# Tile 1's query/key groups on tile 0's weights, in an attention and feed-forward layer

**Trace summary.** One profiled execution on the slowest core, in us unless ns is written; L12 is line 12 of the kernel. 1 busy time (PEld: TensorE's weight loads), 2 busy tenths in 40 slices (PEclk: granted clock), 3 DMA queues, 4 the chain that ended last, 5 costly groups with the idle time before them and its releaser, 6 DMA issues.

```text
span 1600.3 us, 24657 instructions; the slowest of 8 cores (1594.4 to 1600.3 us)
## 1 busy us (share of the span) xinstructions
PE 1552.9 (97%) x9200; PEld 745.4 (47%) x9200; DVE 624.3 (39%) x1037; ACT 505.0 (32%) x721; POOL 220.3 (14%) x412
## 2 busy tenths in 40 slices
PE   6789999999999999999999999999999999999998
PEld 2444445544454444544445444554445544455443
DVE  0742316522264233632246322562226623265113
ACT  2532234422343223332234322433224432343110
POOL 5112220021100111011110111101111011110000
PEclk9789999999999999999999999999999999999999
DMA  9999995299833998249881698727986289727551
GB/s 157 207 150 186 180 159 97 54 164 157 140 73 70 178 155 137 62 87 173 153 137 38 120 172 143 119 54 126 173 138 110 61 137 166 127 50 123 90 93 53
DMA packets 83636, 198.89 MB, mean 124 GB/s; under 512 B 11712, under 2 KB 20032, under 8 KB 83520
## 3 DMA queue, kind: packets, MB, share of 16 engines
q0 software_dynamic: 64896, 161.51, 64.5%
q1 hardware_dynamic: 18624, 35.81, 6.2%
HBM read 325.19 MB, written 16.78 MB: 214 GB/s over the span
## 4 chain that ended last, share of the span: by engine, by line
PE 93%; DMA 2%; DVE 2%; ACT 1%; issue 1%; POOL 0%; DVEq 0%; ACTq 0%; POOLq 0%
PE sc L456 41%; PE dn L365 21%; PE dn L416 7%; PE dn L278 6%; PE pvb L278 6%; PE dn L285 3%; PE pvb L285 2%; PE sc L326 2%; PE sc L278 2%; PE pvb L345 1%; DMA wv<-wv_d 1%; DMA gu<-wgu_d 1%; ACT y_fm L599 1%; PE pvb L392 1%; PE sc L285 1%
## 5 line engine op out<-in xcount | busy, mean ns | idle before, releaser
L456 PE MATMUL sc<-y_fm,gu 128*128 128x512 bf16 (+2 forms) x2800 | 617.9, 377 | 2.8 <-DMA gu<-wgu_d 2.8
L456 PEld LDWEIGHTS sc<-y_fm,gu 128*128 128x128 bf16 x2800 | 272.4, 98 | 328.8 <-issue 5.4
L806 DVE TENSOR_TENSOR h_sb<-pt,sc 128x512 bf16<-128x512 bf16 x191 | 131.1, 687 | 652.6 <-PE sc L456 603.0
L365 PE MATMUL dn<-wd,h_sb 128*128 128x512 bf16 x1536 | 346.2, 379 | 2.9 <-ACT y_fm L599 2.9
L625 ACT ACTIVATE pt<-sc,consts 128x512 bf16<-128x512 f32 x191 | 131.4, 689 | 310.8 <-PE sc L456 310.7
L365 PEld LDWEIGHTS dn<-wd,h_sb 128*128 128x128 bf16 x1536 | 144.2, 98 | 171.1 <-issue 4.9
L928 POOL DMA_DIRECT2D gu<-wgu_d x174 | 92.0, 529 | 677.8 <-PE sc L456 644.4
L590 ACT ACTIVATE pt<-sc,consts 128x1024 f16<-128x1024 f32 x112 | 129.9, 1205 | 169.3 <-PE sc L326 169.1
L416 PE MATMUL dn<-wo,attn_fm 128*128 128x512 f16 x512 | 117.5, 383 | 1.3 <-ACT attn_fm L595 1.3
L918 POOL DMA_DIRECT2D qk<-wqk_d x112 | 59.8, 538 | 350.6 <-PE sc L278 226.8
L787 DVE SCALAR_TENSOR_TENSOR r<-dn,consts,y_tm 128x512 f32<-128x512 f32 x64 | 48.0, 751 | 129.0 <-PE dn L365 129.0
(11 more groups left out here) (122 smaller groups left out, 1124.1 us busy)
## 6 DMA issues: line engine op xcount, KB each, us to landing
gu<-wgu_d POOLq DMA_DIRECT2D x174, 512.0 KB, 7.2
qk<-wqk_d POOLq DMA_DIRECT2D x112, 256.0 KB, 7.4
out_tm<-r SPq DMA_DIRECT2D x32, 512.0 KB, 2.6
rotb<-qraw SPq DMA_DIRECT2D x232, 64.0 KB, 5.8
x<-x_fm POOLq DMA_DIRECT2D x16, 512.0 KB, 13.9
xt<-x_tm POOLq DMA_DIRECT2D x30, 256.0 KB, 7.1
wd<-wgu_d POOLq DMA_DIRECT2D x12, 512.0 KB, 12.9
wd<-wd_d POOLq DMA_DIRECT2D x24, 256.0 KB, 9.8
```

What stands on the lines that cost most here:

```text
L365: mm = e.matmul(out=bank(D_BANK[p]), lhsT=h_sb[:, hc * TILE + w * 128:hc * TILE + (w + 1) * 128], rhs=wd[:, hc * 1024 + half * 512:hc * 10 ...
L456: mm = e.matmul(out=bank(b0 + part)[:, w0 * 128:w1 * 128], lhsT=wt[:, part * 1024 + dc * 128:part * 1024 + (dc + 1) * 128], rhs=y_fm[:, dc ...
L806: e.tensor_tensor(out=h_sb[:, hc * TILE:(hc + 1) * TILE], in0=a_sb[hc % 2], in1=bank(gu_bank(t, hc) + 1), op=ALU.mult).then_inc(G["h"], 1)
```

**Starting point.**

- median of 3 runs: 1603.2 us
- profiled execution: 1601.83 us
- its span (slowest core): 1600.3 us
- TensorE busy: 1552.9 us (97%)
- VectorE, ScalarE busy: 624.3, 505.0 us
- written by DMA: 198.89 MB, mean 124 GB/s

**Computes.**

```
qkv = x @ W_qkv                              # x: 16 x 2048 x 1024
q, k, v = split(qkv)                         # 16 heads of 64
q, k = rotary(q * 64**-0.5), rotary(k)       # windows of 128; each sees itself and the one before
p = softmax(where(mask, -max, q @ k.T))
x = layernorm(x + (p @ v) @ W_out)
h = silu(x @ w_gate.T / 127) * (x @ w_up.T / 127)     # hidden 3072, integer weights
x = layernorm(x + h @ w_down.T / 127)
```

**Change tried.** Tile 1's query/key groups read the same sixteen places as tile 0's, so the loads into the ring for tile 1 are gone. Tile 0's attention by token and two of its buffers of probabilities move from the hidden state's place to the down weights' place (columns 18 to 24 of 24), so gate/up weights 9 to 11 are loaded once these are read, and the loads into the gate/up ring wait until the weights in it are used. Tile 1's input is issued after two of the eight pieces of the output weights, ahead of the other six. Tile 0's groups 12 to 15 are spread over pairs 1 to 3; tile 1's groups 0 to 2 follow pairs 5 to 7, groups 3 to 9 stand in the output projection, 10 to 15 among gate/up blocks 0 to 5, and the values among every second block from 8. The rotations of tile 1 follow the normalised windows on VectorE. The down weights are loaded two after each of the first twelve blocks.

```diff
-LEAD_1 = 3
-SLOT_1 = {(22 * k) // 20: LEAD_1 + k for k in range(NQKV - LEAD_1)}
+SLOT_1 = {hc: 10 + hc for hc in range(6)}
+SLOT_1.update({8 + 2 * k: 16 + k for k in range(8)})
+AMONG_0 = {0: [(0, 10), (0, 11)], 1: [(0, 12)], 2: [(0, 13)], 3: [(0, 14), (0, 15)], 5: [(1, 0)], 6: [(1, 1)], 7: [(1, 2)]}
+FREE_1 = [2, 2, 7, 8, 9, 10, 13, 14]
...
-WD_AFTER = {5: (0, 2), 6: (2, 4), 7: (4, 6), 8: (6, 8), 9: (8, 10), 10: (10, 13), 11: (13, 16)}
-WD_AFTER.update({12 + i: (16 + i, 17 + i) for i in range(8)})
+WD_AFTER = {hc: (2 * hc, 2 * hc + 2) for hc in range(12)}
...
-        attn0 = [h16[:, i * 1024:(i + 1) * 1024] for i in range(WPT)]
+        wd16 = wd.ap().bitcast(F16)
+        attn0 = [wd16[:, (20 + i) * 1024:(21 + i) * 1024] for i in range(WPT)]
...
@@ TensorE, qkv(t, i)
-                    if t == 0:
+                    if t < 2:
                         wt = q0_home[i]
                         e.wait_ge(q0_ld[i], 16)
...
@@ TensorE, tile 0
-                if p < 3:
-                    qkv(0, 10 + 2 * p)
-                    qkv(0, 11 + 2 * p)
+                for t, i in AMONG_0.get(p, []):
+                    qkv(t, i)
             transp(0, 0)
             pv(0, 7)
+            qkv(1, 3)
             outp(0, 0)
             transp(0, 1)
-            qkv(1, 0)
+            qkv(1, 4)
             outp(0, 1)
             transp(0, 2)
             y_transp(0, 0)
+            qkv(1, 5)
             outp(0, 2)
             transp(0, 3)
             y_transp(0, 1)
-            qkv(1, 1)
+            qkv(1, 6)
             outp(0, 3)
             y_transp(0, 2)
-            qkv(1, 2)
+            qkv(1, 7)
+            qkv(1, 8)
             y_transp(0, 3)
+            qkv(1, 9)
...
@@ VectorE, tile 0's pairs and projection
-                if 1 <= p <= 3:
-                    rope_cos(0, 4 + p)
-                if 2 <= p <= 5:
-                    rope_sin(0, 2 + p)
+                if p == 1:
+                    rope_cos(0, 5)
+                if p == 2:
+                    rope_sin(0, 4)
+                    rope_sin(0, 5)
+                if p == 3:
+                    rope_cos(0, 6)
+                if p == 4:
+                    rope_sin(0, 6)
+                    rope_cos(0, 7)
+                if p == 5:
+                    rope_sin(0, 7)
...
                 y_norm(0, w)
-            rope_cos(1, 0)
-            rope_sin(1, 0)
+                rope_cos(1, w)
+                if w < 3:
+                    rope_sin(1, w)
...
@@ GpSimd, issue of loads
             for dc in range(DC):
+                if dc == 2:
+                    e.wait_ge(G["qk_mm"], 16)
+                    x16_load(1, 0)
+                    x16_load(1, 1)
                 e.dma_start(out=wo[:, dc * 1024:(dc + 1) * 1024], in_=wo_d[dc]).then_inc(G["wo"], 16)
-            e.wait_ge(G["qk_mm"], 16)
-            x16_load(1, 0)
-            x16_load(1, 1)
-            for i in range(3):
-                qk_load(1, i)
-            g0_loads(0, 3)
-            qk_load(1, 3)
-            g0_loads(3, 5)
-            qk_load(1, 4)
-            g0_loads(5, 8)
-            qk_load(1, 5)
-            g0_loads(8, 10)
+            g0_loads(0, 9)
+            e.wait_ge(G["pv_mm"], 8)
+            g0_loads(9, 10)
+            e.wait_ge(G["t_mm"], 4)
+            g0_loads(10, 12)
             for hc in range(HC):
-                if slot_of(0).get(hc, NQKV) + 3 < 16:
-                    qk_load(1, slot_of(0)[hc] + 3)
-                if hc < 2:
-                    g0_loads(10 + hc, 11 + hc)
-                elif hc < 5:
-                    gu_load(10 + hc)
+                for i in range(*WD_AFTER.get(hc, (0, 0))):
+                    wd_load(i)
+                if hc in (4, 5):
+                    e.wait_ge(G["qk_mm"], 30 if hc == 4 else 32)
+                    gu_load(8 + hc)
+                elif hc == 6:
+                    gu_load(14)
                 elif hc >= 12 and hc + 3 < HC:
                     gu_load(hc + 3)
```

More of the change, by code:

```diff
@@ L41 @@
 EPS = 1e-5
-WD_AFTER = {5: (0, 2), 6: (2, 4), 7: (4, 6), 8: (6, 8), 9: (8, 10), 10: (10, 13), 11: (13, 16)}
-WD_AFTER.update({12 + i: (16 + i, 17 + i) for i in range(8)})
+WD_AFTER = {hc: (2 * hc, 2 * hc + 2) for hc in range(12)}
 QKV_BANK = [0, 1, 2, 3] + [(4, 6, 7, 5)[i % 4] for i in range(20)]
-QKV_BANK_1 = [0, 1, 2] + [(4, 6, 7, 5)[i % 4] for i in range(21)]
+QKV_BANK_1 = [6, 7, 6, 0, 4, 0, 4, 0, 4] + [(6, 7, 5, 4)[i % 4] for i in range(15)]
 QK_BANK_0 = [4, 5, 6, 7, 4, 5, 6, 7] + [6, 7] * 4
@@ L203, in build_core_program, with raw_of, rot_of, rot_done @@
         spare += [r2[i // 2].ap().bitcast(F16)[:, (i % 2) * 1024:(i % 2 + 1) * 1024] for i in range(4)]
-        raw_of = lambda t, j: qraw[j % 2].ap() if t or j < 2 else spare[2 * j - 4]
-        rot_of = lambda t, j: rotb[j % 2].ap() if t or j < 2 else spare[2 * j - 3]
-        attn0 = [h16[:, i * 1024:(i + 1) * 1024] for i in range(WPT)]
-        pt_of = lambda t, u: h16[:, (2 + u % 4) * 1024:(3 + u % 4) * 1024] if t == 0 and u % 4 >= 2 else pt[u % 2].ap()
-        attn0_w = h16[:, 0:4096].rearrange("p (w c) -> p w c", w=WPT)
+        def raw_of(t, j):
+            if t == 0 and j >= 2:
+                return spare[2 * j - 4]
+            return spare[2 * j + 4] if t == 1 and j in (2, 3) else qraw[j % 2].ap()
+        def rot_of(t, j):
+            if t == 0 and j >= 2:
+                return spare[2 * j - 3]
+            return spare[2 * j + 5] if t == 1 and j in (2, 3) else rotb[j % 2].ap()
+        def rot_done(t, j):
+            if t == 0:
+                return rot0[j], 64
+            if t == 1:
+                return (rot0[j], 128) if j in (2, 3) else (rot[j % 2], 64 * (1 if j < 2 else j // 2))
+            return rot[j % 2], 64 * (3 + 4 * (t - 2) + j // 2 + 1)
+        wd16 = wd.ap().bitcast(F16)
+        attn0 = [wd16[:, (20 + i) * 1024:(21 + i) * 1024] for i in range(WPT)]
+        pt_of = lambda t, u: wd16[:, (16 + u % 4) * 1024:(17 + u % 4) * 1024] if t == 0 and u % 4 >= 2 else pt[u % 2].ap()
+        attn0_w = wd16[:, 20480:24576].rearrange("p (w c) -> p w c", w=WPT)
         gx_home = [x16.ap().bitcast(BF16)[:, i * 2048:(i + 1) * 2048] for i in range(2)]
@@ L261, in qkv @@
                         e.wait_ge(G["qk_ev"], i - 3 if i < 8 else i - 1)
-                elif t == 1 and i >= 7 or t > 1 and PLACE[i] >= 8:
+                elif t == 1 and i < 12:
+                    if i in (3, 4):
+                        e.wait_ge(G["exp"] if i == 3 else G["nrm"], 15 if i == 3 else 8)
+                    elif i < 9:
+                        e.wait_ge(G["qk_ev"], 15 + i if i < 3 else 16 + i - 1)
+                    elif i < 11:
+                        e.wait_ge(G["r1"], i - 2)
+                    else:
+                        e.wait_ge(G["ty_ev"], 4)
+                elif t == 1 or PLACE[i] >= 8:
                     last = i - 4 if t == 1 else ORDER[PLACE[i] - 4]
@@ L273, in qkv @@
                     else:
-                        n = 16 * (t - 1) + i
+                        n = 16 * (t - 2) + i
                         wt = qk[n % 3]
@@ L403, in outp @@
                         if w == 0:
-                            e.wait_ge(G["qk_ev"], 16)
+                            e.wait_ge(G["qk_ev"], 18 + half)
                         else:
@@ L572, in qkv_out @@
                     if i % 2 == 0 and t:
-                        e.wait_ge(G["rope"], 8 * t + j - 1)
+                        e.wait_ge(G["rope"], 8 * t + j - 1 if t > 1 else FREE_1[j])
                     e.copy(out=raw_of(t, j)[:, (i % 2) * 512:(i % 2 + 1) * 512], in_=src).then_inc(G["qk_ev"], 1)
@@ L638, in on_scalar @@
                 exp(0, 2 * p + 1)
-                if p < 3:
-                    qkv_out(0, 10 + 2 * p)
-                    qkv_out(0, 11 + 2 * p)
+                for t, i in AMONG_0.get(p, []):
+                    qkv_out(t, i)
             t_out(0, 0)
+            qkv_out(1, 3)
             t_out(0, 1)
-            qkv_out(1, 0)
+            qkv_out(1, 4)
             rstd_1(0, 0)
@@ L647, in on_scalar @@
             ty_out(0, 0)
+            qkv_out(1, 5)
             rstd_1(0, 1)
@@ L650, in on_scalar @@
             ty_out(0, 1)
-            qkv_out(1, 1)
+            qkv_out(1, 6)
             rstd_1(0, 2)
             ty_out(0, 2)
-            qkv_out(1, 2)
+            qkv_out(1, 7)
+            qkv_out(1, 8)
             rstd_1(0, 3)
             ty_out(0, 3)
+            qkv_out(1, 9)
             for hc in range(HC):
@@ L717, in rope_sin @@
                 rb = rot_of(t, j).rearrange("p (c n) -> p c n", c=2)
[L718 to L721, removed]
+                e.wait_ge(*rot_done(t, j))
                 e.tensor_tensor(out=rb, in0=rb, in1=sinb, op=ALU.mult).then_inc(G["rope_s"], 1)
@@ L814, in rope_among @@
             def rope_among(t, hc):
+                if t == 1 and hc == 1:
+                    rope_sin(1, 3)
+                    rope_cos(1, 4)
+                if t == 1 and hc == 2:
+                    rope_sin(1, 4)
```

(36 more changed lines are left out.)

**Forecast.** TensorE was taken as the bound, busy 1552.9 of 1600.3 us. Gate/up starting near 116 instead of 112.4 us and taking 107 rather than 122 us gave 11 us gained: 1592 us, range 1586 to 1600.

**Effect.** About level: a run takes 0.39% less time than it did.

The changed kernel takes 1596.95 us at the median of 6 runs, against 1603.79 us for the kernel before in the same sessions: 0.9961 of its time (95% interval 0.9947 to 0.9975), a gain of some 6 us, of 4.0 to 8.5 us by the interval.

A forecast was written before the change was run, and what follows sets the result against it.

The forecast's parts named there:

- The forecast had 11 us: Whole of tile 0: it was to end near 223 instead of 234.4 us, 11 us gained.
- The dropped reload: Tile 1's query/key weights are no longer loaded again; nothing waited for that load, so nothing was counted for it.
- Gate/up, forecast 122 to 107 us: Tile 0's gate/up: 24 x 3.45 + 14 x 1.73 = 107 us rather than 122, partly by less clock loss.
- The attention, forecast to end about 2 us sooner: Tile 0's attention: TensorE was to reach the output projection about 2 us sooner.
- two waits of 4.90 and 4.20 us for rotated queries: Tile 0's attention: these TensorE waits were to be replaced by a stall of 4 to 5 us at pair 5.
- one of 4 to 5 us for tile 1's input: Pair 5 of tile 0's attention: input issued about 63 us, landing near 72, TensorE stalled 4 to 5 us.
- some 9 us off a landing time of 16.6 to 20.3 us: Load of tile 1's input: six output weights, 1.5 MB, come later, some 9 us at 170 GB/s.
- The projection, forecast to grow by some 5 to 6 us: Tile 0's output projection: three rotations of about 2 us between windows add some 6 us to VectorE's chain.
- The way to no gain: Pair 5: input still takes 20 us, TensorE stands until 83 us with clock halved, end at 1605 us; no chance given.

**Why the forecast of a gain was right and its size was not.**

**The main cause.** Seven groups of eight products, 1.73 us each, left tile 0's gate/up, where TensorE waited 0.65 us at most on any core, for its attention and output projection, where it waited 17.4 us. Gate/up fell from 120.4 to 107.2 us on the mean of the cores, by 13.2 us, 12.1 of them the groups; attention and projection grew by 7.6 us, since only 4.5 of the 12.1 us of groups found idle time or a higher clock there. The net is 5.6 us, and the measured gain 0.39% (0.25 to 0.53%) of 1603.79 us, some 6 us. The forecast had 11 us: what it missed is that the attention grew.

**The dropped reload.** The forecast counted nothing for it, because nothing waited for it. By itself that is so: the kernel before without those loads took 0.9996 of its time. But it is what the gain rests on in the schedules tried. With the reload put back into the changed kernel, TensorE waited 14.05 us for a gate/up weight while the DMA share (the mean busy share of the 16 DMA engines) stood at 1.07 to 1.09, gate/up took 122.8 us, and the kernel took 1613.03 us. With the down weights also as late as before it took 1610.77 us. Before, the queue was as full (1.05 to 1.09) but kept up with the slower gate/up; so in these schedules loads for which nobody waited were the next limit. How much of that is the queue's bytes, and how much the order in which GpSimd issued the loads and stood for their landings, the runs do not separate.

**Gate/up, forecast 122 to 107 us.** The 107 us, 24 blocks and 14 groups added up, was right (107.2 measured). The 122 was that of one core, which started gate/up at a low clock (6.35 us for sixteen products instead of 3.62); the mean was 120.4, so this term was 13.2 and not 15 us.

**The attention, forecast to end about 2 us sooner.** It ended 2.2 us later on the mean (36.5 instead of 34.3 us), and this is the step that failed. Three more groups came in, 5.2 us. The forecast let two waits of 4.90 and 4.20 us for rotated queries go and one of 4 to 5 us for tile 1's input come, 4.6 us less; with the groups that makes 0.6 us more and not 2 less, so some 2.6 us had to come from a term that it did not write down, in all likelihood a higher clock. Measured, the waits of the attention fell by 2.1 us only, from 12.6 to 10.5, which leaves some 0.9 us for the clock.

The place of the wait was right: the group after pair 5 stood for tile 1's input. Its size was 6.4 us on the mean of the cores (4.35 to 8.50), and the first group behind it ran at about half clock on every core, 3.20 to 3.57 us instead of 1.89. The forecast took some 9 us off a landing time of 16.6 to 20.3 us, for the 1.5 MB of output weights that now come later. That came out well: it gives 7.6 to 11.3 us, and the slowest core showed 7.9 to 11.5. But TensorE waits for both halves of the input, the second issued 0.7 us after the first and landed 11.5 us after that, some 12 us in all; the forecast counted 9, about the middle of the two. Over the cores the later half landed in 8.0 to 11.5 us.

**A second chain was missed.** With the input's wait taken away (three groups then multiply other data, which a real kernel cannot do), the attention became only 0.7 us shorter: pair 6 then waited 2.4 to 8.0 us for tile 0's last queries, whose rotation starts from the same last group as the input's load. The change had moved that group one pair later, and the slowest of the transfers that rotate, beside a burst of other loads, took 5.9 to 9.8 us by core, against 6.2 to 7.1 before. Holding those loads back was not tried. With the last groups back after pair 2 and no wait for the input (by the same other data), the attention took 33.2 us, 3.3 us less than in the changed kernel, and the kernel 1591.46 us. So with the input's wait out of the way and the last groups earlier, the time is that of the forecast, 1592 us, instead of 1596.95.

**The projection, forecast to grow by some 5 to 6 us.** It grew by 5.4 us, as forecast, but only in part by the cause that was named, three rotations on VectorE's chain; that the size fitted is partly luck. With all rotations but the first put behind the last window it took 33.5 us, 2.5 us less. The other 3.0 us are what is left of the four more groups, 6.9 us of products: the waits in the projection were 2.1 us shorter in that run than in the kernel before (2.7 instead of 4.8 us), and its first sixteen products took 3.62 us instead of 4.1 to 5.4.

**The way to no gain** was an input that still takes 20 us. It did not come: six of the eight output weights are issued behind the input now, and it landed in 11.5 us at most on any core, where it had taken 16.3 to 20.3.

**What to carry to other kernels.**

Moving work into idle time gains at most what the slower chains there allow: follow each wait back to where its chain starts, and look for a second chain that starts at the same place, since taking one away may only uncover the other. A transfer for which nobody waits can still be the next limit once the stage around it is quickened; the DMA share beside TensorE's busy time shows how near it is. Where an engine waits for a load in two halves, size the wait by the half that lands last, and expect it to differ between cores (8.0 to 11.5 us here). And write down every term of a sum: what was to make the attention shorter here was left unsaid.

**What the runs showed of the hardware that was not expected.**

DMAs that turn 64 KB within the core took longer once other loads were issued beside them. The rotation's transfers of tile 0's last keys and queries, issued by SyncE, on the slowest core of the changed kernel:

```profile
DMA to landing us min/median/max: 2.4/3.8/8.4
```

and of the kernel before, where the DMA share was 1.08 to 1.13 in each 5 us from 50 to 70 us:

```profile
DMA to landing us min/median/max: 5.6/5.9/7.1
```

The eight transfers of the changed kernel fall into two lots. The first four went out at 61.10 to 62.91 us, with the DMA share at 0.65 between 60 and 65 us:

```profile
DMA to landing us min/median/max: 2.4/2.5/3.1
```

The last four went out at 65.58 to 67.40 us, while the input, six output weights and nine gate/up weights were issued (65.40 to 74.86 us):

```profile
DMA to landing us min/median/max: 4.5/7.4/8.4
```

Over the cores the slowest of the last four took 5.9 to 9.8 us. The Trainium skill, "DMA: Bandwidth & Descriptors", section on queues, rings and completion order, says that each DMA engine takes turns between the queues that have work, a packet at a time; the trace agrees in that transfers of SyncE's queue are slowed, not stopped, by GpSimd's, and shows no order of packets.

After 8.50 us in which TensorE stood, a group took 3.31 us instead of 1.89, that is at its lower level of 1.2 GHz rather than 2.4 for most of it; the granted clock from 75 to 80 us was 0.50. The Trainium skill, "TensorE: Matmul & The Clock Gate", part 1, says that an idle array is throttled to the lower rate and that activity releases it; the trace agrees.
